# AdaLN block with differential attention and a ternary gated FFN: half a down projection moved ahead of the next tile's gate products

## The edit

In `_schedule`, for the tiles 4, 8 and 12 (`lag`), the first half (h = 0) of D of the tile before (3, 7, 11) is put into the stream ahead of the G and U of that tile. Behind U of tiles 4, 8 and 12 stand then two parts of D's second half, with the two XT of the next tile among them, and the other six parts go between the eight PT. All other tiles keep their order, and no instruction is added or taken away.

```diff
--- before.py
+++ after.py
@@ -156,16 +156,23 @@
     lead = [("XT", t, h) for t in range(0, NT, 4) for h in range(2)]
     stream = []
     for t in range(NT + 1):
+        downs = [[("D", t - 1, h, part) for part in range(8)] if t else [] for h in range(2)]
+        turn = [("XT", t + 1, h) for h in range(2)] if (t + 1) % 4 and t + 1 < NT else []
+        lag = t % 4 == 0 and 0 < t < NT
+        if lag:
+            stream += downs[0]
+            downs[0] = []
         if t < NT:
             stream += [(kind, t, ib, half) for ib in range(NIB) for kind in "GU" for half in range(2)]
-        downs = [[("D", t - 1, h, part) for part in range(8)] if t else [] for h in range(2)]
-        if (t + 1) % 4 and t + 1 < NT:
-            downs[0][2:2] = [("XT", t + 1, 0)]
-            downs[0][5:5] = [("XT", t + 1, 1)]
-        stream += downs[0]
+        first = downs[0] or downs[1][:2]
+        for h, key in enumerate(turn):
+            stream += first[h * len(first) // 2:(h + 1) * len(first) // 2] + [key]
+        if not turn:
+            stream += first
+        rest = downs[1][2:] if lag else downs[1]
         for q in range(8):
             stream += [("PT", t, q)] if t < NT else []
-            stream += downs[1][q:q + 1]
+            stream += rest[q * len(rest) // 8:(q + 1) * len(rest) // 8]
 
     def latest(*pairs):
 
```

## The computation

```python
h = layernorm(x) * (1 + ca) + sa
x = x + ga * attn(h)             # 16 pairs of heads of width 32, a pair's softmaxes subtracted,
                                 # 2048 keys for each query, RMS over 64, then Wo
h = layernorm(x) * (1 + cb) + sb
hq = act_quant(h)                # per token, 8 bits
p = silu(hq @ tern(w_gate)) * (hq @ tern(w_up))          # inner width 4096
x = x + gb * (act_quant(p) @ tern(w_down))               # act_quant needs the token's max over 4096
```

## Baseline

| | before |
|---|---|
| median of 3 runs | 2144.92 us |
| the profiled execution's own time | 2148.5 us |
| its span, slowest core | 2147.4 us (cores: 2128.9 to 2147.4) |
| TensorE busy | 1791.5 us, 83% |
| ScalarE busy | 1327.0 us, 62% |
| VectorE busy | 1202.7 us, 56% |
| mean granted TensorE clock, this core | 0.843 |
| chain that ended last | PE 50%, DVE 15%, DMA 13%, issue 11%, ACT 5% |

### One profiled run, no edit

How to read it: one execution, slowest core, us unless ns; L and a number is a source line. 1 busy time by engine, 2 the same in 40 slices (tenths; PEclk the granted TensorE clock), 3 DMA queues, 4 the chain that set the end, 5 groups by cost and what they waited for, 6 DMA issues and landing times.

```text
span 2147.4 us, 43147 instructions; the slowest of 8 cores (2128.9 to 2147.4 us)
## 1 busy us (share of the span) xinstructions
PE 1791.5 (83%) x15432; PEld 906.9 (42%) x15432; DVE 1202.7 (56%) x1938; ACT 1327.0 (62%) x1398; POOL 382.7 (18%) x427
## 2 busy tenths in 40 slices
PE   2787775999877778889898989988898899869997
PEld 1332222454444434444444444444444444434443
DVE  4646577587767655454425555542454554336774
ACT  3544455888887666677787667778676677721110
POOL 1014454244335200001011011001111010010000
PEclk8899898555555888999869999995899999869999
DMA  9969886577999320423410413423123422302224
GB/s 183 194 163 260 242 247 204 170 236 234 276 282 295 122 66 26 121 67 95 124 38 26 124 55 95 124 77 86 26 62 88 124 70 80 124 1 89 89 89 147
DMA packets 107776, 280.15 MB, mean 130 GB/s; under 512 B 11825, under 2 KB 40754, under 8 KB 99122
## 3 DMA queue, kind: packets, MB, share of 16 engines
q1 hardware_dynamic: 71682, 149.46, 24.3%
q0 software_dynamic: 35888, 127.93, 21.8%
HBM read 271.00 MB, written 25.23 MB: 138 GB/s over the span
## 4 chain that ended last, share of the span: by engine, by line
PE 50%; DVE 15%; DMA 13%; issue 11%; ACT 5%; POOL 4%; DVEq 1%; another core or an unknown queue 1%; SPq 0%; ACTq 0%; POOLq 0%
PE pvz L823 9%; PE pm L837 8%; PE pv L837 8%; PE pb L803 6%; PE pm L851 5%; ACT eB L1012 3%; DMA qd<-qo 3%; DMA wfp<-wd 3%; PE pb L837 3%; DMA wds<-wdq 2%; PE pb L809 2%; DMA wB<-wmod 2%; DVE nrm L1229 1%; POOL yr L634 1%; PE pv L851 1%
## 5 line engine op out<-in xcount | busy, mean ns | idle before, releaser
L1010 ACT ACTIVATE eA<-pb,mneg 128x1024 bf16<-128x1024 f32 x512 | 570.6, 1115 | 363.9 <-PE pb L804 355.9
L1012 ACT ACTIVATE eB<-pb,mneg 128x1024 bf16<-128x1024 f32 x512 | 566.9, 1107 | 15.2 <-PE pb L810 15.0
L823 PEld LDWEIGHTS pvz<-vv,eA 128*128 128x128 bf16 x4096 | 208.1, 110 | 217.5 <-issue 164.9
L823 PE MATMUL pvz<-vv,eA 128*128 128x65 bf16 x4096 | 252.0, 214 | 57.3 <-DVE nrm L1229 54.6
L803 PE MATMUL pb<-qq,kk 32*128 32x512 bf16 x512 | 238.1, 465 | 37.1 <-ACT eA L1010 10.5
L809 PE MATMUL pb<-qq,kk 32*128 32x512 bf16 x512 | 238.4, 466 | 35.4 <-ACT eB L1012 35.2
L823 PE MATMUL pvz<-vv,eB 128*128 128x65 bf16 x4096 | 253.5, 214 | 0.0
L810 PE MATMUL pb<-qq,kk 32*128 32x512 bf16 x512 | 242.4, 473 | 0.0
L804 PE MATMUL pb<-qq,kk 32*128 32x512 bf16 x512 | 241.9, 472 | 0.0
L622 POOL TENSOR_TENSOR dif<-nrm 128x256 f32<-128x256 f32 x64 | 62.0, 969 | 943.5 <-DVE nrm L1229 943.5
L823 PEld LDWEIGHTS pvz<-vv,eB 128*128 128x128 bf16 x4096 | 201.7, 112 | 0.0
(11 more groups left out here) (233 smaller groups left out, 2759.7 us busy)
## 6 DMA issues: line engine op xcount, KB each, us to landing
wds<-wdq SPq DMA_DIRECT2D x128, 512.0 KB, 4.3
wfp<-wd POOLq DMA_DIRECT2D x32, 1024.0 KB, 9.0
vv<-vd SPq DMA_DIRECT2D x64, 260.0 KB, 4.4
xt<-wg POOLq DMA_DIRECT2D x16, 1024.0 KB, 11.4
xt<-wu POOLq DMA_DIRECT2D x16, 1024.0 KB, 7.1
kk<-kd SPq DMA_DIRECT2D x128, 128.0 KB, 2.8
wfp<-wg POOLq DMA_DIRECT2D x16, 1024.0 KB, 7.0
wfp<-wu POOLq DMA_DIRECT2D x16, 1024.0 KB, 6.5
```

The lines of the kernel that those rows point to most:

```text
L823: ins = t.matmul(pvz[:, o:o + VW], e[:, 512 * h + 128 * c:512 * h + 128 * (c + 1)], va, start=(j == 0 and h == 0 and c == 0), stop=(j == 7 ...
L1010: s_.activation(eA[s % 2][:], pb0[:], AF.Exp, scale=float(SCAL), bias=mneg[:, 2 * p:2 * p + 1]).then_inc(sm("exp_a"), 1)
L1012: s_.activation(eB[s % 2][:], pb1[:], AF.Exp, scale=float(SCAL), bias=mneg[:, 2 * p + 1:2 * p + 2]).then_inc(sm("exp_b"), 1)
```

## Measured

New time over old: 1.0071, so slower.

The change makes the kernel slower: 2165.98 us, median of 7 runs, against 2151.14 us for the kernel before, median of 7 runs. The ratio is 1.0071, with a 95% interval of 1.0044 to 1.0097. Medians in this document are over all executions, ratios and intervals over those alone in which neither half of the chip ran clearly slower at a lower clock, so a ratio can differ a little from the quotient of the two medians beside it. The forecast was 2140.3 us and slightly faster.

A forecast was written before the change was run, and what follows sets the result against it. ScalarE was taken to bound steps without filler, TensorE those with down projection and the end after 1893 us. Terms: -6.5 + 2.4 + 1.5 - 2 = -4.6 us, giving 2140.3 us, range 2132 to 2149.

The forecast's parts named there:

- Attention takes in one half more, for 2.4 us and 1.5 us of waits.: In attention: four steps go from 2.3 us to about 2.9, +2.4 us, plus some 1.5 us of waits behind the last PT.
- way to the other side: In each lull, TensorE waits 4 us or more on weight blocks and VectorE; end wins only 2 us; about 2156 us.
- 3.2 us a step: Steps with down projection, paced by TensorE: 25 activations in 40 us read as 12.5 steps of 3.2 us.
- About -1 us at each of the two inner boundaries.: At the two inner boundaries: D parts and PT crowd each other less, about -1 us each.
- 6.5 us off the end.: Behind attention, after 1893 us: one half D (7.6 us) less, partly lost to idling, fewer weight-block waits; -6.5 us.
- forecast idle time: At the end, before tile 12's first quantised piece: TensorE idle about 2 us, with only two D parts ahead.

## Looking back

### Why the prediction was wrong

The forecast was 2140.3 us, range 2132 to 2149, with 8 chances in 100 for slower by over 0.5%. Measured were 2165.98 us and a ratio of 1.0071.

- **The main cause was not in the sum.** The prediction let the change do one thing, moving three halves of the down projection. The new code also places the turn of the next tile (XT) behind parts 4 and 8 of the half projection instead of 2 and 4, and by it the VectorE work on the next tile's rows, one step later than the old turn would put it. Then one piece of that work stands right ahead of the attention normalisation, which comes every eighth step: in the first group the row statistics, where TensorE waits 3.32 us in place of 0.73, and in the groups behind the scaling of the rows, 1.57 us in place of 0.38. The eight steps that hold these waits and what follows them take 37.6 us together in place of 25.1. The kernel before with this VectorE work alone one step later, all else untouched, is slower by a ratio of 1.0066 (1.0023 to 1.0108). The change with that work alone put back can't be told from the kernel before, 0.9981 (0.9941 to 1.0021). With the turn put back too, it is a little faster, 0.9975 (0.9954 to 0.9996). So the measured loss is, in the main, that one step on VectorE. A smaller part is the turn itself: with the VectorE work put back, the turn at its new place still makes each of the three stretches of gate and up work that end in a lull (the steps between two groups that hold next to no filler) longer, by 2.5, 2.5 and 3.1 us. The step that failed was reading the diff: the line that spreads the turns over the half projection holds for nearly all tiles, not for the three alone, and its effect was put at nothing.
- **"Attention takes in one half more, for 2.4 us and 1.5 us of waits."** The prediction set the first two lulls against the last steps of the stretches behind them and so charged for one lull in all, 3.9 us. With the halves alone moved, the third lull, which has no such stretch behind it, is 2.8 us longer; the three together are 5.3, 4.7 and 2.8 us longer. The net was about right, the waits in it were not: TensorE waits for weight blocks in the three lulls, 11.8 us together as the median of the cores and 4.0 us in the third, where the kernel before has none. With the change, a weight block stood in SyncE's queue behind the load of the residual rows, which waited 3.8 us for a store to land. With the halves moved and that load queued ten steps behind the end of a down projection in place of two, the waits fall to 6.6 us and the lulls are 7.3 us shorter together, though the stretch behind attention is 3.6 us longer in that execution and the totals overlap (0.9958 and 0.9975). The prediction had named late weight blocks as its way to the other side, at 4 us or more a lull. They were there, at 2.1 to 5.9 us a lull on the slowest core with the change, but they were not what made the kernel slower. (A small slip in a reading: one of the 25 activations behind "3.2 us a step" isn't an exponential, and 24 make 3.3 us.)
- **"About -1 us at each of the two inner boundaries."** Too small. With the halves alone moved, the two stretches between the lulls are 7.3 and 8.9 us shorter than before, and each with the lull ahead of it 2.0 and 4.2 us shorter. All of attention behind the first lull's start was forecast at 1.9 us more and has 3.4 us less.
- **"6.5 us off the end."** Right in kind, too large. The boundary behind tile 12 takes 15.9 us with the change, where the cores of before have a median of 20.3: 4.3 us. The forecast was worked out on a core on which it took 22.4 us, the longest of the eight. The forecast idle time is there, 3.06 us where 2 were expected. Over the eight cores the part behind attention is 2.1 us shorter with the change and 4.7 us with the halves alone. The later boundaries vary by 1 to 2 us and more between cores.
- The forecast sum for what the halves do, -4.6 us, stands beside the measured 2148.85 us against 2153.02 with the halves alone. That it came so near is in part luck: the inner boundaries gave 4 us more than forecast and the end 2 us less.

What stays open: with the load later in the change, 6.9 us of waits for weight blocks are left of 13.1 (medians of the cores). How much of that is bandwidth, and how much the stores that wait for VectorE in the same queue, wasn't tried. Nor is it known what the turn itself costs in all.

### What to carry to other kernels

When a schedule is made by code, compare the two schedules that come out, item by item, and not the diff's intention; work that hangs by an offset on the moved item moves too, here into the one step in eight where it is in the way. The row statistics, a chain of 2.4 us on VectorE, which is busy for 55% of the span, cost TensorE 2.6 us of waiting and then some of its clock, because it landed right ahead of the operation that frees a shared PSUM bank: there the place in the stream counts, not the share of busy time. In an in-order DMA queue keep a load that waits for a store's landing out from between loads that compute is about to need; here, queued eight steps later, it gave the second lull 4.4 us back (60.8 us against 65.2, with the halves moved), though the total doesn't resolve the gain.

### What the runs showed of the hardware

A short standstill of TensorE can cost more than its own length. Windows of core 7 with the change: before, during and after the wait for the normalisation (width, busy us of PE, PEld, DVE, ACT, POOL, then PEclk):

```profile
859.30:861.20 1.90, 1.86 (x12) 0.66 (x8) 1.81 (x2) 1.73 (x2) 0.00 (x0) 1.00 0.39 104
861.20:864.40 3.20, 0.00 (x0) 0.00 (x0) 2.08 (x11) 0.97 (x2) 0.00 (x0) 1.00 0.53 147
864.40:867.50 3.10, 3.02 (x24) 1.51 (x25) 0.52 (x1) 1.38 (x2) 1.34 (x2) 0.53 0.02 5
867.50:869.00 1.50, 1.50 (x16) 0.78 (x15) 0.00 (x0) 0.74 (x1) 0.00 (x0) 0.82 0.00 0
```

TensorE does nothing for 3.2 us, and the granted clock of the next 3.1 us is 0.53, near the lower level of 1.2 GHz; the eight matmuls of that step take 2.93 us where 1.90 is usual. That is the 0.86 us by which the next step, 178, is longer as well. Behind the shorter wait of 1.57 us in step 305, the clock of the same core stays at 1.00 (1261.2 to 1264.0) and step 306 takes 2.81 us as before. The page TensorE: Matmul & The Clock Gate of the Trainium skill, section Part 1: The HAM clock gate (the "warmup" mystery), says that the clock depends on how busy TensorE has been recently and knows two states. The windows agree: 0.53 right behind the idle stretch, and 0.82 already in the last one.

Also unexpected: the medians of single steps repeat closely from kernel to kernel. Step 177 takes 6.58 to 6.70 us in the four kernels that have VectorE's work one step later, and 3.54 us in the four others. The time of the slowest core spreads over 7 us and more between executions of one kernel, so a difference of 3 us in one place shows in such a table and not in the total.
